# Layers between attention and scan, chunks 0 to 2, interleaved with the next chunk's attention

## The edit

The work of a chunk between attention and scan becomes a list of tasks with a place k (0 to 81) each. For chunks 0 to 2 task k runs in half step k after the start of the next chunk's attention, on every engine; chunk 3's tasks run one after another when attention is over. All PSUM of this work goes through the ring of three banks that the transposed scores use: every entry is filled by TensorE and taken by ScalarE, in one order. Much elementwise work goes from VectorE to GpSimd. `xc`, `sz`, `delta` and `dxc` of chunks 0 to 2 are stored to DRAM and loaded back when attention is over, since attention still occupies their place. V with its ones is 16 columns wide instead of 32, and `weigh` does a step in one burst instead of two.

```diff
-        vaug = arena_v[:, :].rearrange("p (j h e) -> p j h e", j=TILES, h=HEADS)
+        vaug = arena_v[:, 0:4096].rearrange("p (j h e) -> p j h e", j=TILES, h=HEADS)
...
+        kept_dram = nc.dram_tensor("kept_rows", (4, P, HALVES, S), F32, kind="Internal").ap()
...
-        LAG = 3
+        ATTN_T, WO, STATS1, RSTD1, NORM1, STATS2, RSTD2, PRE1 = 7, 9, 11, 13, 15, 17, 19, 21
+        XT1, FC, DOWN, STATS3, RSTD3, NORM3, STATS4, RSTD4, PRE2 = 23, 25, 31, 37, 39, 41, 43, 45, 47
+        XT2, PRE, GATE, SILU, DTL, BREP, CREP, BT, DT = 49, 51, 55, 59, 62, 63, 64, 65, 66
+        BMAX, DIAG, CAP, SOFTPLUS, DELTA, BMOST, BND_IN, BND_EXP, KEEP, BND_ABS, BOUND = 67, 68, 69, 71, 73, 74, 76, 76, 77, 79, 81
+        WORK = 82
+        def work_at(h):
+            return [(c, h - 2 * step_base[QUADS * (c + 1)]) for c in range(CHUNKS - 1)
+                    if 0 <= h - 2 * step_base[QUADS * (c + 1)] < WORK]
...
+        entries = [("max", u) for u in range(FIRST - 1)]
+        for s_ in range(STEPS):
+            for m in range(2):
+                entries += [("st", s_, 2 * m), ("st", s_, 2 * m + 1)]
+                entries += [e for c, k in work_at(2 * s_ + m) for e in entries_of(c, k)]
+            entries += [("max", v) for v in turn_at[s_]]
+        entries += [e for k in range(WORK) for e in entries_of(CHUNKS - 1, k)]
...
+        LAG = 4
...
# DMA queue, behind attention
+            for c in range(CHUNKS - 1):
+                sp.wait_ge(xz_kept[c], 32)
+                sp.wait_ge(dd_kept[c], 32)
+                for n, kept in enumerate((delta, dxc, xc, sz)):
+                    sp.dma_start(kept[:, :, CW * c:CW * (c + 1)],
+                                 kept_dram[n, :, :, CW * c:CW * (c + 1)]).then_inc(back[c], 16)
...
# GpSimd: norms, squares, softplus' caps, delta, dxc, the bound's input
+            for h in range(2 * STEPS):
+                for c, k in work_at(h):
+                    chunk_work(c, k)
+            for k in range(WORK):
+                chunk_work(CHUNKS - 1, k)
...
# TensorE
+            def open_entry(*e):
+                if entry_at[e] >= RING:
+                    pe.wait_ge(taken, entry_at[e] - RING + 1)
+                return entry_bank(*e)
...
-            def weigh(u, j, part):
+            def weigh(u, j):
...
                 for n in range(4):
-                    ins = mm(pv_ps[32 * n:32 * n + 32, lo:hi], vaug[:, j, 4 * quad + n, :],
-                             probs[:, s % 3, n, lo:hi], start=(j == 0 and part == 0),
-                             stop=(j == steps[u] - 1 and part == 1), tile_position=(0, 32 * n),
-                             skip_group_check=True)
+                    ins = mm(pv_ps[32 * n:32 * n + 16, q0:CW], vaug[:, j, 4 * quad + n, :],
+                             probs[:, s_ % 3, n, q0:CW], start=(j == 0), stop=(j == steps[u] - 1),
+                             tile_position=(0, 32 * n), skip_group_check=True)
...
+                        for step in weigh_at[2 * s_ + m]:
+                            weigh(*step)
+                        for c, k in work_at(2 * s_ + m):
+                            chunk_work(c, k)
...
# ScalarE
+            def take(out, func, *e, **k):
+                src = k.pop("part", entry_bank(*e))
+                act.wait_ge(filled, nth(*e))
+                f(out, src, func, **k).then_inc(taken, 1)
+            def chunk_work(c, k):
...
+                if k == SILU:
+                    act.wait_ge(taken, nth("gate", c, HALVES - 1))
+                    nc.scalar.preload_act_table_set("silu_and_others")
+                    for now, kept in ((xc_now, xc), (sz_now, sz)):
+                        z = own(c, now, kept)
+                        f(z, z, ACT.Silu).then_inc(silu_done, 1)
+                    nc.scalar.preload_act_table_set("natural_log_exp_and_others")
+                    if c < CHUNKS - 1:
+                        for n, now in ((2, xc_now), (3, sz_now)):
+                            act.wait_ge(silu_done, 2 * c + n - 1)
+                            act.dma_start(kept_dram[n, :, :, t], now).then_inc(xz_kept[c], 16)
...
# VectorE keeps the statistics, the largest B and the bound's scan
+                        for c, k in work_at(2 * s_ + m):
+                            chunk_work(c, k)
...
-            for k in range(ROUNDS):
-                if k == 0:
-                    pre_norm(2, 1, 2)
...
+            for k in range(WORK):
+                chunk_work(CHUNKS - 1, k)
```

More of the change, by code:

```diff
@@ L338, in build @@
         for s_, (u, j) in enumerate(step_unit):
[L339 to L350, removed]
+            weigh_at[2 * s_ + LAG].append((u, j))
         Y_AT, YOUT_AT, STATS5, RSTD5_AT, NORM5, RSTD6_AT, NORM6 = 2, 3, 4, 5, 6, 7, 8
@@ L489, in _ @@
                                             pattern=[[-P, SUBS], [NST, 32]], channel_multiplier=-1), 18)
-            for k in range(ROUNDS):
[L491 to L497, removed]
+            g = nc.gpsimd
@@ new lines, in normalised, with post_norm @@
+            def normalised(k, c, tile_of, out):
+                t = TILES * k + TPC * c
+                pool.wait_ge(rstd_of[k], c + 1)
+                for i in range(TPC):
+                    ins = g.tensor_scalar(out[:, c % 2, i, :], tile_of(i), moments[:, t + i, 0:1],
+                                          rstd[:, t + i:t + i + 1], ALU.subtract, ALU.mult)
+                return ins
+            def post_norm(k, c, nth_norm, done):
+                normalised(k, c, lambda i: sub[:, TPC * c + i, :], nrm).then_inc(norm_done, 1)
+                pool.wait_ge(norm_done, nth_norm)
+                xs = x[:, TPC * c:TPC * (c + 1), :]
+                g.tensor_tensor(xs, xs, nrm[:, c % 2, :, :], ALU.add).then_inc(done, 1)
@@ new lines, in chunk_work @@
+            def chunk_work(c, k):
+                if k == NORM1:
+                    post_norm(1, c, 2 * c + 1, x1_done)
+                if k == PRE1:
+                    pool.wait_ge(xT_ps[0], CHUNKS)
+                    if c >= 2:
+                        pool.wait_ge(filled, nth("xT2", c - 2))
+                    normalised(2, c, lambda i: x[:, TPC * c + i, :], xn).then_inc(xn_done[1], 1)
+                for m in range(HT):
+                    if k == FC + m:
+                        pool.wait_ge(taken, nth("fc", c, m))
+                        g.tensor_tensor(hid[:, m, :], hid[:, m, :], hid[:, m, :], ALU.mult).then_inc(relu2_done, 1)
+                if k == NORM3:
+                    post_norm(3, c, 2 * c + 2, x2_done)
+                if k == PRE2:
+                    pool.wait_ge(filled, nth("xT1", c))
+                    normalised(4, c, lambda i: x[:, TPC * c + i, :], xn).then_inc(xn_done[2], 1)
+                if k == DIAG:
+                    pool.wait_ge(b_max_done, c + 1)
+                    if c:
+                        pool.wait_ge(filled, nth("bmost", c - 1))
+                    for i in range(TPC):
+                        ins = g.tensor_scalar(diag[:, i, :], ident[:, :], bmax[:, c, i:i + 1], None, ALU.mult)
+                    ins.then_inc(diag_done, 1)
+                if k == CAP:
+                    pool.wait_ge(taken, nth("dt", c, HALVES - 1))
+                    g.tensor_scalar(sp, sp, 20.0, None, ALU.min).then_inc(dt_capped, 1)
+                if k == DELTA:
+                    pool.wait_ge(sp_ln, c + 1)
+                    if c:
+                        pool.wait_ge(dd_kept[c - 1], 32)
+                    g.tensor_scalar(own(c, delta_now, delta), sp, 1e-4, 10.0, ALU.add, ALU.min).then_inc(delta_done, 1)
+                    pool.wait_ge(delta_done, c + 1)
+                    pool.wait_ge(silu_done, 2 * c + 1)
+                    g.tensor_tensor(own(c, dxc_now, dxc), own(c, delta_now, delta), own(c, xc_now, xc),
+                                    ALU.mult).then_inc(dxc_done, 1)
+                if k == BND_IN:
+                    pool.wait_ge(taken, nth("bmost", c))
+                    pool.wait_ge(dxc_done, c + 1)
+                    most = b_most.rearrange("p (a t) -> p a t", a=1).to_broadcast([P, HALVES, CW])
+                    g.tensor_tensor(bnd_h, own(c, dxc_now, dxc), most, ALU.mult).then_inc(bnd_prod, 1)
+                    pool.wait_ge(bnd_prod, c + 1)
+                    g.tensor_scalar(bnd_h, bnd_h, 10.0, -10.0, ALU.min, ALU.max).then_inc(bnd_in, 1)
@@ L720, in turn_out, with chunk_work @@
                 ins.then_inc(oT_ps, 1)
[L722 to L726, removed]
-                for i in range(TPC):
[L728 to L734, removed]
+            def chunk_work(c, k):
+                t = slice(CW * c, CW * (c + 1))
+                if k == ATTN_T:
+                    pe.wait_ge(attn_done, QUADS * (c + 1))
+                    b = open_entry("attnT", c)
+                    for i in range(TPC):
+                        ins = tr(b[:, P * i:P * (i + 1)], attn[:, c % 2, i, :], ident[:, :])
+                    ins.then_inc(filled, 1)
+                if k == WO:
```

(117 more changed lines are left out.)

451 lines of the change are left out of this document (176 added, 275 removed).

## What the kernel has to compute

```python
# 1. causal attention, 16 heads of 8
score = Q @ K.T / sqrt(8) + mask;  p = exp(score - rowmax(score));  out = (p / p.sum(-1)) @ V @ WO
# 2. feed-forward: h = x @ W1.T (512 wide, ternary weights plus a low-rank part)
out = relu(h)**2 @ W2.T
# 3. selective scan (state 16, 256 channels)
xp, z = split(x @ W_in.T);  xc = silu(causal_conv4(xp) + conv_b)
dt_low, B, C = split(xc @ W_x.T)                     # 64, 16, 16
delta = min(softplus(dt_low @ W_dt.T + b_dt) + 1e-4, 10)
h_t = clip(exp(delta*A) * h_{t-1} + clip(delta*B*xc, -10, 10), -20, 20)
y = clip((h * C).sum + xc*D, -50, 50) * silu(z);  out = y @ W_out.T
# 4. linear layer with a low-rank part
```

## Baseline

| what | value |
|---|---|
| median of 3 runs | 1015.73 us (1012.33 to 1021.65) |
| profiled execution, its own time | 1020.8 us |
| its span in the profile | 1019.3 us |
| busy: TensorE, VectorE, ScalarE, GpSimd | 786.7, 779.0, 501.8, 259.7 us |
| granted TensorE clock, mean | 0.834 |

### One profiled run, no edit

The page is one execution under the profiler, slowest core; times in us unless marked ns, Lnnn a source line. Parts: engine busy times, 40 slices in busy tenths (PEclk is TensorE's granted clock), DMA queues, the critical chain, the costliest instruction groups (busy, mean ns, idle before and its releaser), DMA issues.

```text
span 1019.3 us, 15960 instructions
## 1 busy us (share of the span) xinstructions
PE 786.7 (77%) x5993; PEld 298.2 (29%) x5993; DVE 779.0 (76%) x1195; ACT 501.8 (49%) x1062; POOL 259.7 (25%) x168
## 2 busy tenths in 40 slices
PE   0769999899999999999988899956555654664553
PEld 0433333333333333323334555421111211111112
DVE  7576776888787898898641636649999999999973
ACT  1422555666675777787896344633333232332210
POOL 9000000000000000000002210008877776677650
PEclk9965788999997999999999999975677767667775
DMA  3330213002000000000000000000000000000000
GB/s 103 89 98 2 63 31 66 1 2 27 8 1 2 2 2 1 2 2 2 3 1 1 0 1 1 1 0 0 1 1 0 1 10 1 1 11 1 1 10 11
DMA packets 19601, 14.32 MB, mean 14 GB/s; under 512 B 3855, under 2 KB 19396, under 8 KB 19524
## 3 DMA queue, kind: packets, MB, share of 16 engines
q1 hardware_dynamic: 19524, 13.31, 5.7%
HBM read 8.91 MB, written 4.19 MB: 13 GB/s over the span
## 4 chain that ended last, share of the span: by engine, by line
PE 54%; DVE 30%; ACT 8%; issue 5%; POOL 1%; DMA 0%; SPq 0%; POOLq 0%; DVEq 0%; ACTq 0%
PE bank L696 12%; DVE maxcol L1317 10%; PE bank L875 7%; PE bank L673 7%; PE bank L656 6%; DVE arena_v L1533 6%; DVE arena_v L1469 4%; PE bank L900 3%; PE bank L660 3%; PE bank L680 2%; ACT bank L1156 2%; ACT probs L1076 2%; DVE xn L1213 2%; DVE nrm L1213 1%; PE bank L794 1%
## 5 line engine op out<-in xcount | busy, mean ns | idle before, releaser
L1317 DVE TENSOR_REDUCE maxcol<-bank 128x2 f32<-128x1024 f32 (+3 forms) x320 | 329.5, 1061 | 82.3 <-PE bank L660 47.5
L1076 ACT ACTIVATE probs<-bank 128x512 f32<-128x512 f32 (+3 forms) x640 | 301.5, 537 | 129.8 <-PE bank L680 77.0
L875 PE MATMUL bank<-arena_k,sel 32*128 32x512 f32 x512 | 108.1, 903 | 122.9 <-DVE arena_v L1469 122.3
L696 PE MATMUL bank<-probs,arena_v 128*32 128x256 f32 (+3 forms) x2560 | 191.8, 379 | 0.0
L1156 ACT ACTIVATE bank<-bank,neg_ag 128x512 f32<-128x512 f32 x128 | 79.2, 657 | 201.8 <-PE bank L875 201.8
L511 POOL TENSOR_TENSOR arena_v<-arena_v,c_rep 128x1024 f32<-128x1024 f32 x64 | 150.7, 2354 | 54.5 <-DVE arena_v L1533 54.5
L496 POOL TENSOR_TENSOR probs<-probs 128x512 f32<-128x512 f32 x16 | 16.3, 1045 | 559.8 <-ACT probs L1099 559.8
L1533 DVE TENSOR_TENSOR_SCAN arena_v<-bank,carry,arena_v 128x512 f32<-128x512 f32 x128 | 156.7, 1265 | 0.0
L673 PE MATMUL bank<-arena_q,arena_k 51*128 51x512 bf16 (+3 forms) x640 | 132.5, 369 | 7.8 <-ACT probs L1076 7.7
L656 PE MATMUL bank<-arena_k,arena_q 48*128 48x512 bf16 (+3 forms) x640 | 126.4, 376 | 7.5 <-DVE maxcol L1317 5.5
L502 POOL TENSOR_SCALAR arena_v<-arena_v 128x1024 f32<-128x1024 f32 x64 | 66.9, 1045 | 113.1 <-DVE arena_v L1469 108.8
(11 more groups left out here) (201 smaller groups left out, 709.6 us busy)
## 6 DMA issues: line engine op xcount, KB each, us to landing
split_parts<-parts SPq DMA_DIRECT2D x8, 384.0 KB, 3.4
arena_q<-split_parts SPq DMA_DIRECT2D x48, 64.0 KB
arena_k<-split_parts SPq DMA_DIRECT2D x48, 64.0 KB
x<-in_L_attn_x SPq DMA_DIRECT2D x4, 256.0 KB, 3.1
arena_q<-maxT SPq DMA_DIRECT2D x64, 3.0 KB
out_x<-x SPq DMA_DIRECT2D x4, 256.0 KB, 2.3
probs<-in_L_ffn_w_fc SPq DMA_DIRECT2D x1, 256.0 KB
probs<-in_L_ffn_w_proj SPq DMA_DIRECT2D x1, 256.0 KB
```

The lines of the kernel that those rows point to most:

```text
L696: ins = mm(pv_ps[32 * n:32 * n + 32, lo:hi], vaug[:, j, 4 * quad + n, :], probs[:, s % 3, n, lo:hi], start=(j == 0 and part == 0), stop=(j ...
L875: return mm(dst, sel[rows, sub, :], src[rows, hf, CW * c:CW * (c + 1)], start=True, stop=True, tile_position=(32 * blk, 0))
L1076: f(probs[:, s_ % 3, n, q0:CW], st_bank[(4 * s_ + n) % 3][:, q0:CW], ACT.Exp, scale=DK ** -0.5).then_inc(exp_done, 1)
L1317: v.tensor_reduce(maxcol[:, w_ % 2, i, 2 * m:2 * m + 2, g], job_banks("piece", gp)[:, :, 0:w], AX.X, ALU.max).then_inc(scores_max, 1)
```

## Forecast, written ahead of the run

The prediction took TensorE, with little bare idle time, to bound attention. From 1015.7 us it took off 56 for the stretch before the scan and added 43 in attention: 1003 us, 8 times in 10 between 970 and 1040.

## Timing with the edit

The edit cost 7.7% of the run time.

The changed kernel takes 1093.17 us (median of 4 runs, 1090.43 to 1101.58) against 1016.47 us: ratio 1.077, 95% interval 1.069 to 1.085. The prediction said 1003 us, 8 times in 10 between 970 and 1040. Some executions of one and the same kernel run at a lower granted clock and take some 2% longer; ratios here leave those out, and where a kernel was run only once, it isn't known which kind it was.

A forecast was written before the change was run, and what follows sets the result against it.

The forecast's parts named there:

- What bounds attention: Attention, 175 to 475 us: TensorE, already busy 283.54 of 300 us, has little bare idle time; three added chunks cost it 87 us.
- 20 us of the added work fall into waits: Attention: a busy TensorE isn't a full one, so 20 us of the added 87 us are absorbed in waits.
- The row behind this step: Profile rows of attention's half step: it repeats every 1.11 us, the weight load waiting 0.41 us for ScalarE's bank.
- The weighted sum in one burst, 24 us saved: Attention: one burst of four matmuls instead of two bursts of eight records saves 0.15 us in each of 160 steps.
- The sum: Attention: 87 us of added TensorE work less 24 for the burst and 20 for waits leaves 43 us lost.
- slow case: Shared ring stalls all engines, nothing absorbed, chunk 3's chain 95 us: 1015.7 - 41 + 63 = 1038 us; slower by over 1%: 0.33.
- The stretch between, 56 us saved: Between attention and scan: one chunk alone takes an estimated 80 us instead of four chunks' 136, giving back 56 us.
- in one clause: Stretch before the scan: GpSimd in place of VectorE, with some thirty hand-offs and a sagging clock, raises 64 us to 80.
- Hidden stores and loads, unchanged scan: New stores and loads of chunks 0 to 2 hide behind chunk 3's work; the scan is unchanged; neither adds time.

## Afterwards

### Why the prediction was wrong

The forecast was 1003 us: 56 us back from the stretch between attention and scan, 43 us lost in attention. Measured were 1093 us: 44 us back, 121 us lost. The main cause: attention is bounded by TensorE's list, which is worked off in order, and the three chunks' work went into that list at full price. TensorE was busy 94 us more in attention (438 to 533 us) and idle 27 us more (25 to 52 us). Matmuls whose results nobody uses, busy 89 us and put into the kernel before alone, made it 70 us longer.

- **What bounds attention: right.** The forecast named TensorE, busy 283.54 of 300 us, and priced the moved work at 87 us of its time; TensorE's busy time grew by 94. With short matmuls in place of the moved ones the changed kernel took 39 us less, and 61 us less where ScalarE's and GpSimd's moved work had been cut as well. What failed is what the forecast took off the 87 us, 20 for waits and 24 for the weighted sum, and that it charged nothing for the other engines.
- **20 us of the added work fall into waits: a misread wait.** The row behind this step has a weight load of TensorE waiting 0.41 us for ScalarE. That wait lies under a burst of matmuls that still runs when the next begins, so TensorE has no room there: a small matmul of 192 columns at the same place lengthened the half step by its whole 0.52 us. In the changed kernel TensorE's idle time grew by 27 us where it should have shrunk. That the 89 us of unused matmuls cost only 70 looks like the forecast's 20 us, but is luck: TensorE's idle time fell by 4 us there, and its other matmuls were busy 23 us less, at a granted clock of 0.97 in attention instead of 0.92.
- **The weighted sum in one burst, 24 us saved: the wrong sign in the kernel before, nothing saved in the changed one.** The forecast worked it out as if only TensorE's time counted. That time did fall (191 to 158 us in the changed kernel's attention). But in the kernel before, the single burst alone cost 21 us (ratio 1.020); on top of the unused matmuls it cost 17 us; with the moved work of all three engines cut it cost 16 us. A burst of 1.07 us holds back the next scores, and ScalarE and VectorE run dry for 0.77 and 0.67 us behind it. In the changed kernel itself, going back to two bursts gained only 4 us, within the spread; why is open.
- **The terms that were left out.** The sum counted the moved work on TensorE alone. Cutting ScalarE's and GpSimd's share of it while TensorE's stayed gave 17 us, 11 of them in attention; with all three engines' share cut and two bursts, attention was still 27 us longer than before. In the changed kernel TensorE's idle time ahead of the scores' matmuls, where it waits for a bank of ScalarE or VectorE, grew from 14 to 49 us; 3.38 us at once go by while ScalarE does one chunk's silu. The forecast named the shared ring only in its slow case.
- **The sum.** Forecast were 87 - 24 - 20 = 43 us for attention, measured 94 busy and 27 idle. Of the 78 us between, 44 are the two sums taken off, 27 are TensorE's idle time and 7 its busy time beyond 87. This divides the growth by TensorE's time, not by cause. The costs measured one by one (70, 16 to 21, 11 to 17 and 27 us) come from different kernels, hide in part behind one another and need not add up; how much of the 121 us is the burst's is not shown.
- **The stretch between, 56 us saved: right kind, 12 us too much.** The forecast took 80 us for one bare chunk; it took 93 us, and 44 us were saved. Chunk 3's elementwise work stood on GpSimd, where VectorE idled: put on VectorE, the stretch took 75 us and the kernel 1073 us, 20 us less. The forecast had the mechanism in one clause, and its allowance for it was too small.
- **Hidden stores and loads, unchanged scan: right.** The scan took 336.9 us, as before; and with the same loads the stretch ahead of it shrank to 75 us once VectorE did chunk 3's work, so the loads did not set its end.
- **The slow case** (1038 us) had the right kind, a ring that stalls all engines by turns and a bare chain of 95 us. It counted 63 us for attention instead of 121: it kept the 24 us for the burst, and it charged nothing for the waits that the ring brings.

Why such a move loses here, argued from these numbers: a chunk takes some 29 us of TensorE work from a stretch where TensorE is 85% busy, and puts it where TensorE is 95% busy. It can win only by what is absorbed there, and pays for new hand-offs on top. No run shows that every form of the move must lose; the best one measured took 1073 us.

### What to carry to other kernels

Work moved into a stretch pays the price of that stretch's fullest in-order list; before the move is written, put matmuls of the same size, whose results nobody uses, there and time them, which here would have shown 70 us ahead of the change. In a loop where three engines feed one another with a buffer of one or two steps, the length of the longest burst in the list counts beside its sum: one burst instead of two cost 21 us here, with half the matmul records. An operation that waits for another engine in mid-list can be split into two places: with the attention's output projection alone in two parts two steps apart the kernel took 1008 us instead of 1021 (ratio 0.990), though the profiles show only some 4 us of that at the place of the edit. And read a wait against what its engine does meanwhile: a weight load that waits under running matmuls is no room for more of them.

### What the runs showed of the hardware

- A float32 matmul of 192 columns in every half step lengthened it by 0.52 us near 400 us (1.63 instead of 1.11 us), and one of 512 columns, in pairs, cost some 0.78 us (70 us for 90). One of its two records took 328 ns with 192 columns and 592 ns with 512 (medians): 2.7 times the columns in 1.8 times the time.
- At one size GpSimd's price differs with the operation. On 128 x 1024 float32, in place, `min` with one constant took 2774 ns, `min` then `max` 1041 ns, and `add` then `min` into another tile 3637 ns; a product of two tiles took 2355 ns, against 2 x 684 ns on VectorE before the change. For such products the Trainium skill, GPSIMD Engine Reference, section 4.1 Engine selection, gives GpSimd as about twice as slow and recommends VectorE for elementwise work; 2355 against 1368 ns agrees roughly.
- In the kernel before, TensorE waited 0.75 and 0.69 us within 2.1 us, and the 14 us from there on had a granted clock of 0.76; from 162 to 166 us it was 0.50, the lower of its levels of 1.2 and 2.4 GHz. With the second wait removed it was 1.00. At the next two chunks the wait of 0.69 us stood alone, and the eight matmul records behind it took 1.16 us, as without it, not 2.07. So one such fall was seen. The Trainium skill, TensorE: Matmul & The Clock Gate, section HAM oscillation, says that gaps between bursts of matmuls let the clock fall back to half; the trace agrees (0.50 behind the two waits).
